# Attention chunks all turned over through DRAM, with the mask on ScalarE

## What was changed

All chunks go through DRAM; the transposes by TensorE, their PSUM bank and buffers are gone. The mask is made by ScalarE as relu(1 - 2^126 x adj), which is 1 where there is no edge and 0 where there is one; the scores come out of TensorE scaled by 2^-90 (through the matrix M), so that subtracting this mask and multiplying by 2^90 gives a large negative number where there is no edge. Of each tile's eight remainders, chunks 3, 4 and 7 are subtracted by VectorE and the other five by GpSimd. GpSimd does the eight weightings of a tile in seven steps: two in the first and none in the last. The read-back buffer has four places in place of one, DRAM eight in place of four. The final rows' normalization moves from VectorE to ScalarE in two operations.

```diff
-                    copy(M[:, :, HI, :], mP).then_inc(m_hi, 1)
+                    nc.scalar.activation(M[:, :, HI, :], mP, ACT.Copy, scale=SMALL).then_inc(m_hi, 1)
...
-    Z = 4
-    BY_PE, BY_DMA = 0, 1
-    PE_AV, DMA_FLIP, DMA_PARTS, DMA_AV = 10, 8, 12, 14
+    Z = 8
+    RAWS = 4
+    PARTS, AV = 13, 14
+    DVE_PARTS = (3, 4, 7)
+    POOL_PARTS = (0, 1, 2, 5, 6)
...
-            return NC if a == 2 * NC - 1 else a % NC
+            return NC if a == NC else a % NC
...
+        def released(s):
+            return {0: (8, 7), NC - 1: ()}.get(s % NC, (7,))
...
+        def remainder(eng, k, s):
+            t, a = BODY * k + s - PARTS, (s - PARTS) % BODY
+            eng.wait_ge(flipped_hi, t + 1)
+            return eng.tensor_tensor(by_run(flip[:, a % 2, LO, :]), raw_runs(a % RAWS),
+                                     by_run(flip[:, a % 2, HI, :]).bitcast(F32), ALU.subtract)
...
+            def bounce_out(k, a):
+                sp.wait_ge(flipped, BODY * k + a + 1)
+                sp.dma_start(z_dram[a % Z, :, :], adj[:, a, :]).then_inc(z_out[a % Z], 16)
+
+            def bounce_in(k, a, row_sent=None):
...
+                for b in range(Q):
...
+                    sp.dma_start(flip_raw[b * B:(b + 1) * B, a % RAWS, :].rearrange("k (a e) -> k a e", a=Q),
+                                 z_dram[a % Z, :, :].rearrange("(a k) (b e) -> b k a e", a=Q, b=Q)[b])\
+                        .then_inc(z_back[a % RAWS], 16)
+
+            def body(k):
+                for a in range(BODY):
+                    v = a // NC
+                    turnover = not is_static(k) or 2 * k + v >= 3
+                    bounce_out(k, a)
+                    if a % NC == 1 and turnover:
+                        store(2 * k + v - 3, 1 - v)
+                    if not is_static(k) or BODY * k + a >= 1:
+                        bounce_in(k, a - 1, (1 - v, k - 1 + v) if a % NC == 3 and turnover else None)
...
             def step(k, s, lowest):
-                if live(k, s, 8):
...
-                if not of_pe(s, DMA_PARTS) and live(k, s, DMA_PARTS):
...
+                if (s - PARTS) % NC in POOL_PARTS and live(k, s, PARTS):
+                    remainder(nc.gpsimd, k, s).then_inc(lo_pool, 1)
+                for back in released(s):
+                    if live(k, s, back):
+                        weight(k, s, back)
...
+            def mask(k, s, ahead):
+                t, a = BODY * k + s + ahead, (s + ahead) % BODY
+                if not is_static(k) or t >= 2:
+                    act.wait_ge(masked, t - 1)
+                act.wait_ge(adj_ready, t + 1)
+                nc.scalar.activation(bias[:, a % 2, :], adj[:, a, :], ACT.Relu, bias=one[:, :], scale=-STEEP)\
+                    .then_inc(bias_ready, 1)
...
+                if s % NC == 0 and live(k, s, 8):
+                    exponential(k, s, 8)
+                if live(k, s, PARTS):
+                    rounded(k, s)
+                if s % NC != NC - 1 and live(k, s, 7):
+                    exponential(k, s, 7)
+                if live(k, s, -1):
+                    mask(k, s, 1)
+                if s % NC == NC - 1 and of_tile(k, s, 3):
...
+                    nc.scalar.activation(rows[:, r, :], rows[:, r, :], ACT.Identity, bias=nmean[:, r, :])\
+                        .then_inc(centred, 1)
+                    act.wait_ge(centred, n + 1)
+                    nc.scalar.activation(rows[:, r, :], rows[:, r, :], ACT.Copy, scale=rstd[:, r, :])\
+                        .then_inc(fin_ready, 1)
...
+                if s % NC != 0 and live(k, s, 8):
+                    turn(k, s)
...
+                if (s - PARTS) % NC in DVE_PARTS and live(k, s, PARTS):
+                    remainder(nc.vector, k, s).then_inc(lo_dve, 1)
+                if s % NC == 0 and live(k, s, 8):
+                    turn(k, s)
...
-                if of_pe(s, 9) and live(k, s, 9):
...
-                    for i in range(CH // P):
-                        last = nc.tensor.transpose(turnP[:, i * P:(i + 1) * P],
-                                                   pm[:, slot(a), i * P:(i + 1) * P], ident[:, :])
-                    last.then_inc(turn_done, 1)
...
+                if live(k, s, AV):
+                    a = (s - AV) % BODY
+                    kk, c, m = k + (s - AV) // BODY, a % NC, 2 * k + (s - AV) // NC
+                    parts_wait(pe, kk, a)
+                    if c == 0 and (not is_static(k) or m >= 2):
+                        pe.wait_ge(y_ready, m - 1)
+                    values(accP[a // NC], c, flip[:, a % 2, :, :]).then_inc(av_done, 1)
```

More of the change, by code:

```diff
@@ L40 @@
 BIG = 1e30
+SMALL = 2.0 ** -90
+STEEP = 2.0 ** 126
 def is_static(v):
@@ L450, in stream @@
                     dve.wait_ge(m_hi, 1)
-                    low(M[:, :, LO, :], mP, M[:, :, HI, :]).then_inc(m_lo, 1)
+                    nc.vector.scalar_tensor_tensor(out=M[:, :, LO, :], in0=mP, scalar=SMALL,
+                                                   in1=M[:, :, HI, :].bitcast(F32), op0=ALU.mult,
+                                                   op1=ALU.subtract).then_inc(m_lo, 1)
             def sums(layer, e, f):
@@ L724, in attention @@
     LAST = NT * NC
-    PAIRS = LAST // 2
     PPB = BODY // 2
@@ L745, in attention @@
         bias = sb("bias", [P, 2, CH], BF16)
-        turned = sb("turned", [P, 2, CH], F32R)
         flip = sb("flip_parts", [P, 2, 2, CH], F32R)
-        flip_raw = sb("flip_raw", [P, CH], F32)
+        flip_raw = sb("flip_raw", [P, RAWS, CH], F32)
         q = sb("q", [P, FT, 2, 2 * P], F32R)
@@ L752, in attention @@
         rsum, rinv = sb("rsum", [P, 2, 1], F32), sb("rinv", [P, 2, 1], F32)
-        tick = sb("tick_att", [P, 1], F32)
+        tick, one = sb("tick_att", [P, 1], F32), sb("one", [P, 1], F32)
         rows = sb("rows_att", [P, 2, D], F32)
@@ L756, in attention @@
         veps, rstd = sb("veps_att", [P, 2, 1], F32), sb("rstd_att", [P, 2, 1], F32)
+        nmean = sb("nmean_att", [P, 2, 1], F32)
         scoreP = [ps(f"scoreP{i}") for i in range(4)]
-        turnP = ps("turn_att")
         accP = [ps("accP0"), ps("accP1")]
@@ L766, in attention @@
         z_out = [sem(f"z_out{i}") for i in range(Z)]
-        z_back = sem("z_back")
+        z_back = [sem(f"z_back{i}") for i in range(RAWS)]
+        one_ready = sem("one_ready")
         xt_hi, xt_lo = sem("xt_hi"), sem("xt_lo")
@@ L772, in attention, with walk @@
                                                        ("scores_done", "masked", "mrow_ready", "nmax_ready"))
[L773 to L778, removed]
+        exp_done, weighted, flipped = sem("exp_done"), sem("weighted"), sem("flipped")
+        flipped_hi, av_done = sem("flipped_hi"), sem("av_done")
+        lo_pool, lo_dve = sem("lo_pool"), sem("lo_dve")
+        half_ready, rsum_ready, rinv_ready = (sem(n) for n in ("half_ready", "rsum_ready", "rinv_ready"))
         y_ready, stats_ready, mv_ready = sem("y_att_ready"), sem("stats_att_ready"), sem("mv_att_ready")
         veps_ready, rstd_ready, fin_ready = sem("veps_att_ready"), sem("rstd_att_ready"), sem("fin_ready")
+        nmean_ready, centred = sem("nmean_att_ready"), sem("centred")
         def slot(a):
-            return NC if a == 2 * NC - 1 else a % NC
-        def walk(eng, step, tail=BODY + 4):
+            return NC if a == NC else a % NC
+        def walk(eng, step, tail=BODY + NC):
             for s in range(2 * BODY):
@@ L798, in live, with raw_runs @@
             return not is_static(k) or 0 <= BODY * k + s - back < LAST
[L800 to L806, removed]
         def by_run(part):
             return part.rearrange("p (g a r) -> p a g r", a=Q, g=Q)
-        def raw_runs():
-            return flip_raw[:, :].rearrange("p (a g r) -> p a g r", a=Q, g=Q)
+        def raw_runs(b):
+            return flip_raw[:, b, :].rearrange("p (a g r) -> p a g r", a=Q, g=Q)
         def of_tile(k, s, behind):
@@ L819, in of_tile, with parts_wait @@
             return not is_static(k) or 0 <= n < NT
+        def released(s):
+            return {0: (8, 7), NC - 1: ()}.get(s % NC, (7,))
+        def parts_wait(eng, k, a):
+            c, tile = a % NC, 2 * k + a // NC
+            if c in DVE_PARTS:
+                eng.wait_ge(lo_dve, len(DVE_PARTS) * tile + DVE_PARTS.index(c) + 1)
+            else:
+                eng.wait_ge(lo_pool, len(POOL_PARTS) * tile + POOL_PARTS.index(c) + 1)
+        def remainder(eng, k, s):
[3 more added lines that the diff above has]
+                                     by_run(flip[:, a % 2, HI, :]).bitcast(F32), ALU.subtract)
         block = ctx.enter_context(nc.Block())
@@ L849, in store @@
                     .then_inc(out_sent[s], 16)
[L851 to L862, removed]
-                for b in range(Q):
[L864 to L887, removed]
+            def bounce_out(k, a):
+                sp.wait_ge(flipped, BODY * k + a + 1)
+                sp.dma_start(z_dram[a % Z, :, :], adj[:, a, :]).then_inc(z_out[a % Z], 16)
```

(174 more changed lines are left out.)

## The program it belongs to

```python
# x: 4096 x 256, adj: 4096 x 4096, all float32
h = relu(concat([x, adj @ x]) @ W1)
h = relu(concat([h, adj @ h]) @ W2)
x = layernorm(x + h)

S = adj + eye(n)
h = x @ W
scores = h @ U @ h.T
scores = where(S > 0, scores, -inf)
att = softmax(scores) * (S > 0)
x = layernorm(x + (S * att) @ h)
```

## Baseline

| | |
|---|---|
| time, median of 3 runs | 1686.74 us (1682.96 to 1687.17) |
| the profiled execution | 1686.53 us, span 1684.7 us |
| busy over the span | PE 97%, DVE 62%, ACT 44%, POOL 33% |
| 1200 to 1400 us, busy of 200 us | PE 199.9, DVE 136.4, ACT 83.9, POOL 134.6 |
| granted TensorE clock, 1200 to 1400 us | 1.00 |
| same stretch, DMA | mean share 0.56, 178 GB/s |
| last 85 us | PE busy 65.0, granted clock 0.91 |

### Its profile

One profiled execution on the slowest core, in us unless ns is written; L12 is line 12 of the kernel. 1 busy time (PEld: TensorE's weight loads), 2 busy tenths in 40 slices (PEclk: granted clock), 3 DMA queues, 4 the chain that ended last, 5 costly groups with the idle time before them and its releaser, 6 DMA issues. The chain is left out here.

```text
span 1684.7 us, 28448 instructions
## 1 busy us (share of the span) xinstructions
PE 1641.5 (97%) x8272; PEld 1374.1 (82%) x8272; DVE 1037.7 (62%) x2484; ACT 746.7 (44%) x1462; POOL 557.3 (33%) x489
## 2 busy tenths in 40 slices
PE   8999999999999999999889999999999999999995
PEld 6888888888888888888768788888888888888874
DVE  5555445455566665666666766666766676666773
ACT  5555444455544444444434444443444344444432
POOL 0000000000000000000126566666676676666664
PEclk9999999999999999999999999999999999999998
DMA  8555555556555565565545555555555555555542
GB/s 298 208 206 192 183 192 178 179 204 212 193 179 200 209 202 196 173 214 197 179 178 157 176 179 176 179 182 174 181 178 184 175 174 181 187 179 174 178 158 85
DMA packets 173565, 312.82 MB, mean 186 GB/s; under 512 B 19281, under 2 KB 101201, under 8 KB 173521
## 3 DMA queue, kind: packets, MB, share of 16 engines
q1 hardware_dynamic: 166608, 299.70, 53.2%
q10 hardware_dynamic: 6912, 12.59, 2.0%
HBM read 261.88 MB, written 50.33 MB: 185 GB/s over the span
## 5 line engine op out<-in xcount | busy, mean ns | idle before, releaser
L423 DVE TENSOR_TENSOR adj_parts<-adj_raw,adj_parts 128x512 fp32r<-128x512 f32 x512 | 349.9, 692 | 303.6 <-ACT adj_parts L275 303.0
L275 ACT ACTIVATE adj_parts<-adj_raw 128x512 fp32r<-128x512 f32 x512 | 320.8, 632 | 388.2 <-PE aggP L561 379.2
L916 POOL TENSOR_TENSOR pm<-pm,adj 128x512 f32<-128x512 f32 x256 | 339.5, 1344 | 66.8 <-ACT pm L975 59.8
L252 POOL TENSOR_TENSOR rstd<-veps,neg_half 128x1 f32<-128x1 f32 x32 | 18.0, 564 | 801.9 <-DVE veps L506 801.9
L1067 DVE CUSTOM_DVE_ANT_0 pm<-scoreP,bias 128x512 f32<-128x512 f32 x256 | 176.3, 689 | 166.1 <-PE scoreP L1109 166.1
L982 ACT ACTIVATE turned<-turn_att 128x512 fp32r<-128x512 f32 x128 | 76.8, 600 | 386.6 <-PE turn_att L1151 386.6
L922 POOL TENSOR_TENSOR flip_parts<-flip_raw,flip_parts 128x512 fp32r<-128x512 f32 x128 | 167.0, 1305 | 212.9 <-ACT flip_parts L989 209.8
L975 ACT ACTIVATE pm<-pm,nmax 128x512 f32<-128x512 f32 x256 | 182.1, 715 | 82.0 <-DVE nmax L1076 82.0
L559 PE MATMUL aggP<-adj_parts,node_x 128*128 128x512 f32 x512 | 201.2, 393 | 7.6 <-DVE adj_parts L423 7.6
L1124 PE MATMUL accP<-node_x,flip_parts 128*128 128x512 f32 x512 | 198.3, 421 | 6.4 <-POOL flip_parts L922 6.4
L1107 PE MATMUL scoreP<-node_h,q 128*128 128x512 f32 x512 | 202.6, 396 | 1.2 <-DVE q L999 1.2
(11 more groups left out here) (138 smaller groups left out, 2679.0 us busy)
## 6 DMA issues: line engine op xcount, KB each, us to landing
adj_raw<-adjT SPq DMA_DIRECT2D x256, 512.0 KB, 3.3
adj<-adjN SPq DMA_DIRECT2D x128, 512.0 KB, 3.7
zd<-adj SPq DMA_DIRECT2D x128, 256.0 KB, 2.2
flip_raw<-zd SPq DMA_DIRECT2D x512, 64.0 KB, 2.0
src_raw<-xT SPq DMA_DIRECT2D x8, 512.0 KB, 5.1
h1T<-outT ACTq DMA_DIRECT2D x8, 512.0 KB, 3.5
src_raw<-h1T SPq DMA_DIRECT2D x8, 512.0 KB, 5.2
rows<-x_rows SPq DMA_DIRECT2D x32, 128.0 KB, 3.9
```

The source lines that it names most:

```text
L275: return nc.scalar.activation(out, value, ACT.Copy)
L423: return nc.vector.tensor_tensor(out, value, high.bitcast(F32), ALU.subtract)
L916: nc.gpsimd.tensor_tensor(pm[:, slot(a), :], pm[:, slot(a), :], adj[:, a, :], ALU.mult)\
```

## Timing with the edit

Change in run time: +5.3%.

The changed kernel takes 1774.76 us (median of 4, 1770.62 to 1776.61) against 1685.14 us before. The ratio is 1.0529, with a 95% interval of 1.0504 to 1.0553: slower by 90 us. The profiled execution has a span of 1768.8 us. The convolutions are unchanged: the first score matmul starts at 855.9 us (855.4 before). All of the loss is in the attention. From the first to the last score matmul of line 1138 (1107 before) it took 784.1 us before and takes 869.8 us now, 3.07 and 3.41 us for each of 255 steps.

A forecast was written before the change was run, and what follows sets the result against it. TensorE was taken to bound the attention: 128 chunks losing 0.44 us each remove 56 us, a tile falling from 24.8 to 23.1 us. Most of that gain, less a little for waits, gave 1634 us, range 1624 to 1664.

The forecast's parts named there:

- what the transposes were worth: Attention, TensorE's chain: dropping four transposes of every second chunk saves 0.44 us for each of 128 chunks, 56 us.
- that the compute engines have room: Attention, per 23.1 us tile: GpSimd and ScalarE need about 18.4 us each, VectorE about 17; all have 20% to spare.
- the DMA engines: Attention: 4.4 MB per tile become 6.5 MB, the share rising from 55.5% at 179 GB/s to nearly 90% at about 283.
- a little: Attention: the unsized part of the 56 us gain expected to be lost to waits where several engines meet.
- The step that failed: SyncE's queue: five bounce transfers take about 2.2 us of a 2.9 us step; five steps cover some 4.2 us of transfers.
- The prediction's way to the slower side: Attention: bounce transfers saturate DMA engines or issuing queue; a tile takes 25.3 us, 1703 us in all; chance of slower 0.08.

## Review

### Why the prediction was wrong

**The main cause.** The change made the kernel slower by 90 us because the transfer queue of SyncE became a loop with a full DRAM round trip in it. The queue works in order. It waits until the write of a chunk has landed, which takes 4.5 us where the write was issued right behind a 512 KB adjacency load, as every second one is; then it issues four read-backs of 64 KB and the next load, and only then the next such write. Two steps take 7.0 us in this loop; TensorE needs about 5.7 (728.2 us for 255 steps in a kernel that issues the read-back one step later and loads only a quarter of each adjacency block). With the read-back issued two steps after its write in place of one, and the load one step later with it, the same transfers and the same work took 1645.7 us in place of 1774.8, which is 129 us. With the read-back left as it was and only the adjacency load moved from ahead of that write to behind it, the kernel took 1648.4 us.

**What held: what the transposes were worth.** The prediction took 0.44 us from the chain for each of 128 turned chunks, 56 us. In the kernel with the later read-back and a quarter of each adjacency load (three quarters of the masks and weights are then of old data), the attention from the first to the last score matmul was 55.9 us shorter than before, in one run. The gain is there when the queue does not wait for landings and the loads are small. TensorE was busy for 198.8 of 200 us there, and the queue of SyncE issued for 2.86 of the 2.90 us of a step: so the run does not show that the queue would have let much more than this gain through.

**What held: that the compute engines have room.** The prediction gave GpSimd, ScalarE and VectorE 17 to 18.4 us of work in a tile of 23.1 us. Two durations were low: the mask on ScalarE takes 0.71 us and not 0.62, the remainder on VectorE 1.16 us and not 0.69. Neither set the time; with the quarter loads all of them still ran, and a tile took 22.8 us (728.2 us for 255 steps, times eight).

**What held in part: the DMA engines.** A share of nearly 0.90 was forecast at 283 GB/s. Once the read-back comes two steps behind its write, 0.94 at 275 GB/s is seen. The traffic of whole adjacency loads then costs some 16 us: 1645.7 us with them, 1629.3 us with quarter loads (one run). Whether it is the share of the DMA engines or the longer landing of each transfer (4.3 us for a write against 2.5) was not told apart. The prediction had no such term beyond "a little".

**The step that failed.** The prediction said that the queue of SyncE issues five bounce transfers per step, about 2.2 us in a step of 2.9 us, and that five steps between flip and rounding are enough for some 4.2 us of transfers even when they slow down. The first half leaves out the queue's waits, and it is too small as it stands. Counted from the trace of the changed kernel, the queue spends 2.83 us per step on issuing (400 us less 74.8 us of waits, for 115 writes): the gaps between the issues, the adjacency loads and the rows are in it as well. In the kernel with quarter loads it is 2.86 us in a step of 2.90. So the queue had next to nothing to spare, and the 0.65 us per step that it waited in the changed kernel came on top: 3.48 us per step between 1000 and 1400 us.

The second half is right for one chunk and says nothing of the pace: the read-back of a chunk stands one place behind the next write in an in-order queue, so while it waits for DRAM, no later chunk can be written. Four read-back places and eight in DRAM were there; with the read-back one step later, which they allow, the wait for the landing was gone from the queue's list.

The order of the queue could be read from the diff, and the trace of before already had the wait. Between 1000 and 1400 us of the kernel before, SyncE waited for landings like this (us in total, times, longest):

```profile
SPq L862 <- DMA zd<-adj: 62.0, 48, 2.0
```

It cost nothing there: one chunk in two went this way, the queue waited for 192.5 of the 400 us in all, and TensorE was busy for 199.9 of 200. The size of the loop was harder to read. Writes landed in 2.2 us before, none of them right behind a load, and with that a turn would be 2.2 us, 1.9 us for four read-backs and 0.5 us for the load, 4.6 us for two steps. With the 4.5 us that a write behind a load takes in the changed kernel, the same sum is 6.9 us; 7.0 were measured.

The prediction's way to the slower side was near to this in its words, the bounce saturating "the DMA engines or the issuing queue". It put that way at 1703 us with a small chance, and had no loop to work out the time from. Saturated DMA engines, its first half, were not it: their share was 0.81 in the slow kernel and 0.94 in the one with the later read-back. The queue, its second half, was it, by its waits and by its own work.

**Where a page bears on it.** The Trainium skill, page "DMA: Bandwidth & Descriptors", section "Two DMAs through the same engine are not ordered", has the issuing engine wait on the first DMA's semaphore before it issues a DMA that reads what the first one wrote. The kernel does that, so the wait stays; the trace shows what its place costs, 7.0 us for two steps. The section "Queues, rings and completion order" of the same page says that on each DMA engine the descriptors of one queue are consumed in ring order. The time to land agrees with that: in the changed kernel writes issued right behind a load land in 4.5 us (median) and the others in 3.4 us, and with the load moved behind the write, where no write comes directly after a load, all land in 3.2 us. No run here changed this alone.

### What to carry to other kernels

When a queue issues transfers that depend on one another through DRAM, write its program as a loop and add up one turn: each wait in it for a landing counts in full unless the queue has other work between the write and the read. Add up its issuing too, from the starts in its timeline and not from the length of one issue: here that was 2.8 to 2.9 us per step and not 2.2. Depth in buffers hides latency only if the program reads back late enough to use it. Put a large prefetch behind a small write that somebody will soon wait for, not ahead of it; and when after a change no engine is full, follow the chain of waits and look for such a loop before blaming bandwidth.

### What the runs showed of the hardware

A chunk's write to DRAM that lands later went with a faster kernel: 3.8 us (median) in the slow kernel, 4.3 us in the one that reads back a step later, where the DMA engines were busy for 0.94 of the time.

The subtraction with both inputs in SBUF on VectorE took 692 ns in the convolutions, where GpSimd is all but idle, and from 685 to 1723 ns in the attention of the changed kernel. The time goes with what GpSimd does meanwhile. First GpSimd's, then VectorE's rows of the changed kernel, start us and us:

```profile
1224.45 3.00 POOL L938 TENSOR_TENSOR pm<-pm,adj 128x512 f32<-128x512 f32 x2 [2.26 <-ACT pm L997]
```

```profile
1224.93 1.36 DVE L833 TENSOR_TENSOR flip_parts<-flip_raw,flip_parts 128x512 fp32r<-128x512 f32 x1
1226.22 0.70 DVE L1064 STREAM_TRANSPOSE adj<-pm 128x512 f32<-128x512 f32 x1
```

Beside a weighting by GpSimd the subtraction takes 1.36 us; the transpose behind it, with one input, takes its usual 0.70 us. Of the 44 subtractions between 1000 and 1400 us, GpSimd's work covered 20 from end to end, and 17 of those took 1.33 to 1.39 us; the four with 0.2 to 0.35 us of overlap took 0.69 to 0.87 us. GpSimd pays as well: 17 of its operations took over 1.5 us (up to 1.75, where its weighting otherwise takes 1.29), and each had begun while a subtraction was running. The second of the two weightings above is one, 1.75 us behind a first of 1.29. The Trainium skill, page "SBUF — State Buffer", section "Who interferes with whom", has the rule that a VectorE instruction with two SBUF inputs contends with a GpSimd instruction that reads SBUF, and that one with at most one SBUF input outside the 2-port modes doesn't; the trace agrees on both. No run here took the overlap away, so this rests on the traces alone; and it didn't set the time.
